# Attention scores from scaled fp16 pairs, with the inverse scale in the exponential and on the maxima

## What was changed

The rotary tables carry a factor 2^-16 for both q and k, the halves and the stack become fp16, and the inverse scale is given to the exponential as its scale. As the maxima are found in scaled scores, VectorE multiplies those of each unit by the same factor before ScalarE uses them as a bias. The factor comes from the norm of the weights, to which the biases of q and k are now added. The scaling of the rotary tables on the chip goes, and the raw weights get a buffer of their own.

```diff
+ROPE_DOWN = 2.0 ** -16
+SCORE_UP = DHEAD ** 0.5 * (X_UP * ROPE_DOWN) ** 2
...
-    halves = [sb(f"halves{i}", [P, 2, 4, SEQ], F32R) for i in range(2)]
-    stack = [sb(f"stack{h}", [P, 3, SEQ], F32R) for h in range(GROUP)]
+    halves = [sb(f"halves{i}", [P, 2, 4, SEQ], F16) for i in range(2)]
+    stack = [sb(f"stack{h}", [P, 3, SEQ], F16) for h in range(GROUP)]
-    w_raw = halves[1][:, :, :, :].rearrange("p a k s -> p (a k s)").bitcast(F32)[:, 0:NG * (4 * P + GW)]
+    w_raw = sb("aw_raw", [P, NG * (4 * P + GW)], F32)[:, :]
+    lowest = sb("lowest", [P, 2, QT, GROUP], F32)
...
                 if G == 1:
-                    pool.wait_ge(wsplit, len(w_pieces))
+                    pool.wait_ge(rlo, 2)
...
-            pool.wait_ge(roped, 2)
+            pool.wait_ge(in_rope, 16)
...
-            nc.scalar.activation(squares[:, 0:NG * (4 * P + GW)], w_raw, ACT.Square, accum_out=w_sum[:, 0:1]).then_inc(wsum, 1)
+            nc.scalar.activation(squares[:, 0:4 * NG], bqk_s[:, :, :].rearrange("p g k -> p (g k)"), ACT.Square,
+                                 accum_out=w_sum[:, 2:3]).then_inc(wsum, 1)
+            nc.scalar.activation(squares[:, 4 * NG:4 * NG + NG * (4 * P + GW)], w_raw, ACT.Square, accum_out=w_sum[:, 0:1]).then_inc(wsum, 1)
...
                     last = nc.scalar.activation(probs[u][:, cols], ps_s[:, j % 2, cols], ACT.Exp, bias=negmax[:, par, i, h:h + 1],
+                                                scale=exp_down[:, :],
                                                 accum_out=rowsum[:, par, i, h:h + 1])
...
-            act.wait_ge(in_rope, 16)
-            nc.scalar.activation(rope[:, 0, :, :, :], rope[:, 0, :, :, :], ACT.Copy, scale=rope_down[:, :]).then_inc(roped, 1)
...
-                    last = nc.vector.tensor_reduce(negmax[:, par, i, h:h + 1], ps_s[:, j % 2, cols], AX_X, ALU.max, negate=True)
-                last.then_inc(maxed, 1)
+                    last = nc.vector.tensor_reduce(lowest[:, par, i, h:h + 1], ps_s[:, j % 2, cols], AX_X, ALU.max, negate=True)
+                last.then_inc(found, 1)
+                i0, i1 = UNITS[u][0][0], UNITS[u][-1][0] + 1
+                dve.wait_ge(found, n + 1)
+                nc.vector.tensor_scalar(negmax[:, par, i0:i1, h], lowest[:, par, i0:i1, h], exp_down[:, :], None, ALU.mult).then_inc(maxed, 1)
...
-            nc.vector.tensor_scalar(rope_down[:, :], w_down, 1.0 / X_UP, None, ALU.mult).then_inc(scaled, 1)
+            nc.vector.tensor_scalar(exp_down[:, :], w_down, w_down, 1.0 / SCORE_UP, ALU.mult, ALU.mult).then_inc(scaled, 1)
...
-            rope_q = rope[:, 1, :, :, :].rearrange("p a h s -> p (a h s)")
-            nc.vector.tensor_scalar(rope_q, rope_q, rope_down[:, :], None, ALU.mult).then_inc(roped, 1)
-            dve.wait_ge(roped, 2)
+            dve.wait_ge(scaled, 2)
...
-                     for s in (np.float32(1.0), np.float32(D ** -0.5))], 1).astype(np.float32)
+                     for s in (np.float32(ROPE_DOWN), np.float32(ROPE_DOWN))], 1).astype(np.float32)
```

More of the change, by code:

```diff
@@ L137, in attention @@
     rot = sb("rot", [P, 2, 2, SEQ], F32)
-    halves = [sb(f"halves{i}", [P, 2, 4, SEQ], F32R) for i in range(2)]
-    stack = [sb(f"stack{h}", [P, 3, SEQ], F32R) for h in range(GROUP)]
+    halves = [sb(f"halves{i}", [P, 2, 4, SEQ], F16) for i in range(2)]
+    stack = [sb(f"stack{h}", [P, 3, SEQ], F16) for h in range(GROUP)]
     v_parts = sb("v_parts", [P, 2, 2, QT, GW], F16)
-    w_raw = halves[1][:, :, :, :].rearrange("p a k s -> p (a k s)").bitcast(F32)[:, 0:NG * (4 * P + GW)]
-    w_sum = sb("w_sum", [P, 2], F32)
+    w_raw = sb("aw_raw", [P, NG * (4 * P + GW)], F32)[:, :]
+    w_sum = sb("w_sum", [P, 3], F32)
     ones_f = sb("ones_f", [P, P], F32)
@@ L146, in attention @@
     down = sb("down", [P, 2], I32)
-    rope_down = sb("rope_down", [P, 1], F32)
+    exp_down = sb("exp_down", [P, 1], F32)
     o_up = sb("o_up", [P, 1], F32)
@@ L218, in attention @@
         woscaled = sem("woscaled")
-        roped = sem("roped")
         v1 = sem("v1")
@@ L223, in attention @@
         maxed = sem("maxed")
+        found = sem("found")
         expd = sem("expd")
@@ L278, in stack_head @@
                 for ab in range(2):
-                    src = halves[G % 2][HALF * h:HALF * (h + 1), ab, :, :].bitcast(F32)
-                    dst = stack[h][HALF * ab:HALF * (ab + 1), :, :].bitcast(F32)
+                    src = halves[G % 2][HALF * h:HALF * (h + 1), ab, :, :]
+                    dst = stack[h][HALF * ab:HALF * (ab + 1), :, :]
                     sp.dma_start(dst, src[:, 0:3, :]).then_inc(stacked[h], 16)
-                    low = stack[h][2 * HALF + HALF * ab:2 * HALF + HALF * (ab + 1), :, :].bitcast(F32)
+                    low = stack[h][2 * HALF + HALF * ab:2 * HALF + HALF * (ab + 1), :, :]
                     back = bass.AP(tensor=src.tensor, offset=src.offset + 3 * SEQ,
@@ L399, in k_low @@
                 pool.wait_ge(rhi, 2 * G + 1)
-                nc.gpsimd.tensor_tensor(halves[G % 2][:, :, 3, :], rot[:, 0, :, :], halves[G % 2][:, :, 0, :].bitcast(F32),
+                nc.gpsimd.tensor_tensor(halves[G % 2][:, :, 3, :], rot[:, 0, :, :], halves[G % 2][:, :, 0, :],
                                         ALU.subtract).then_inc(rlo, 1)
@@ L404, in q_low @@
                 pool.wait_ge(rhi, 2 * G + 2)
-                nc.gpsimd.tensor_tensor(halves[G % 2][:, :, 2, :], rot[:, 1, :, :], halves[G % 2][:, :, 1, :].bitcast(F32),
+                nc.gpsimd.tensor_tensor(halves[G % 2][:, :, 2, :], rot[:, 1, :, :], halves[G % 2][:, :, 1, :],
                                         ALU.subtract).then_inc(rlo, 1)
@@ L623, in q_products, with scales @@
                     op0=ALU.add, op1=ALU.mult).then_inc(qmul, 1)
-            def scales(k, norm, done, ready):
+            def scales(k, norm, done, ready, least):
                 dve.wait_ge(done, 1)
@@ L631, in scales @@
                          (n[2], n[1], 1, None, ALU.arith_shift_right, None),
-                         (n[3], n[2], 13, -1, ALU.max, ALU.mult),
+                         (n[3], n[2], least, -1, ALU.max, ALU.mult),
                          (n[4], n[3], -1, 49, ALU.mult, ALU.add),
@@ L756, in _ @@
             ln_apply(1, 0, xn, mv, rstd, ln, ln_rstd)
-            scales(0, ps_m[:, 1, 0:1], wnorm, scaling)
-            nc.vector.tensor_scalar(rope_down[:, :], w_down, 1.0 / X_UP, None, ALU.mult).then_inc(scaled, 1)
+            scales(0, ps_m[:, 1, 0:1], wnorm, scaling, 40)
+            nc.vector.tensor_scalar(exp_down[:, :], w_down, w_down, 1.0 / SCORE_UP, ALU.mult, ALU.mult).then_inc(scaled, 1)
             w_low(0)
@@ L765, in _ @@
             dve.wait_ge(in_rope, 16)
-            dve.wait_ge(scaled, 1)
-            rope_q = rope[:, 1, :, :, :].rearrange("p a h s -> p (a h s)")
-            nc.vector.tensor_scalar(rope_q, rope_q, rope_down[:, :], None, ALU.mult).then_inc(roped, 1)
-            dve.wait_ge(roped, 2)
+            dve.wait_ge(scaled, 2)
             for ab in range(2):
@@ L781, in _ @@
                 dve.wait_ge(rhi, kq + 1)
-                nc.vector.tensor_tensor(halves[0][:, :, 2 if kq else 3, :], rot[:, kq, :, :], halves[0][:, :, kq, :].bitcast(F32),
+                nc.vector.tensor_tensor(halves[0][:, :, 2 if kq else 3, :], rot[:, kq, :, :], halves[0][:, :, kq, :],
                                         ALU.subtract).then_inc(rlo, 1)
@@ L786, in _ @@
                 w_low(k)
-            scales(1, ps_s[:, 1, 0:1], wonorm, woscaling)
+            scales(1, ps_s[:, 1, 0:1], wonorm, woscaling, 13)
             nc.vector.tensor_scalar(o_up[:, :], w_up, wo_up, X_UP * V_DOWN, ALU.mult, ALU.mult).then_inc(woscaled, 1)
@@ L991, in _ @@
             turn_x(0, xn, ln, 0)
-            pe.wait_ge(wsum, 1)
-            nc.tensor.matmul(ps_m[:, 1, 0:1], ones_f[:, :], w_sum[:, 0:1], start=True, stop=True).then_inc(wnorm, 1)
+            pe.wait_ge(wsum, 2)
+            nc.tensor.matmul(ps_m[:, 1, 0:1], ones_f[:, :], w_sum[:, 2:3], start=True, stop=False)
+            nc.tensor.matmul(ps_m[:, 1, 0:1], ones_f[:, :], w_sum[:, 0:1], start=False, stop=True).then_inc(wnorm, 1)
             pe.wait_ge(wsplit, 1)
```

## The program it belongs to

```python
q = _rope((x @ Wq + bq).reshape(b, s, H, DQK).transpose(0, 2, 1, 3))
k = _rope(k.reshape(b, s, H, DQK).transpose(0, 2, 1, 3))
scores = jnp.einsum('bhqd,bhkd->bhqk', q, k) * (1.0 / np.sqrt(DQK))
scores = jnp.where(causal[None, None], scores, -jnp.inf)
probs = jax.nn.softmax(scores, axis=-1)
out = jnp.einsum('bhqk,bhkd->bhqd', probs, v)
# x = x + out @ Wo + bo, then x = x + shared(ln(x)) + expert[argmax](ln(x))
```

## Baseline

| what | before |
|---|---|
| median of 3 runs | 1041.54 us |
| time of the profiled execution | 1032.52 us |
| its span | 1030.7 us |
| TensorE matmul busy | 916.6 us (89%) |
| VectorE busy | 825.4 us (80%) |
| GpSimd busy | 784.9 us (76%) |
| ScalarE busy | 698.6 us (68%) |
| score matmuls (L916), 1024 | 259.8 us, 356 ns each |
| mask matmuls (L919), 512 | 96.3 us, 229 ns each |
| row maxima (L661), 512 | 236.2 us, 482 ns each |
| exponentials (L496), 512 | 268.8 us, 529 ns each; 113.5 us idle ahead of them, released by the maxima |
| low parts of the probabilities (L667), 384 | 228.0 us, 594 ns each |
| stack transfers | 512 of 192 KB, 4.0 us to landing |

### Profiler output for the unedited kernel

The page is one execution under the profiler, slowest core; times in us unless marked ns, Lnnn a source line. Parts: engine busy times, 40 slices in busy tenths (PEclk is TensorE's granted clock), DMA queues, the critical chain, the costliest instruction groups (busy, mean ns, idle before and its releaser), DMA issues. The chain is left out here.

```text
span 1030.7 us, 25930 instructions
## 1 busy us (share of the span) xinstructions
PE 916.6 (89%) x9149; PEld 718.6 (70%) x9149; DVE 825.4 (80%) x1735; ACT 698.6 (68%) x1870; POOL 784.9 (76%) x513
## 2 busy tenths in 40 slices
PE   3489999999999999999999999999974978699995
PEld 1367777777777777777777777777753756488884
DVE  5769889889988888998888899889876777466663
ACT  4367778877878878787888778887752655344442
POOL 3487889988988998898899889888501876547664
PEclk9589999999999999999999999999995998799998
DMA  7695656776765677765668766577714343212220
GB/s 254 135 211 115 154 124 135 171 155 151 150 145 128 147 171 157 153 151 125 137 141 178 159 148 144 126 151 153 173 38 148 109 138 116 57 43 65 65 63 7
DMA packets 71694, 136.38 MB, mean 132 GB/s; under 512 B 13168, under 2 KB 32502, under 8 KB 71312
## 3 DMA queue, kind: packets, MB, share of 16 engines
q1 hardware_dynamic: 68048, 128.39, 54.9%
q0 software_dynamic: 3520, 6.32, 2.1%
HBM read 20.85 MB, written 11.70 MB: 32 GB/s over the span
## 5 line engine op out<-in xcount | busy, mean ns | idle before, releaser
L496 ACT ACTIVATE probs<-ps_s,negmax 128x128 f32<-128x128 f32 (+3 forms) x512 | 268.8, 529 | 114.3 <-DVE negmax L661 113.5
L661 DVE TENSOR_REDUCE negmax<-ps_s 128x1 f32<-128x128 f32 (+3 forms) x512 | 236.2, 482 | 54.6 <-PE ps_s L919 52.9
L916 PE MATMUL ps_s<-stack 128*128 128x128 f32 (+3 forms) x1024 | 259.8, 356 | 15.2 <-DVE wo_lo L795 9.9
L667 DVE TENSOR_TENSOR pt_lo<-ps_pt,pt_hi 128x384 f16<-128x384 f32 (+1 forms) x384 | 228.0, 594 | 27.6 <-ACT pt_hi L504 22.7
L928 PE MATMUL ps_pt<-ident,probs 128*128 128x128 f32 x1280 | 217.9, 285 | 0.1
L942 PEld LDWEIGHTS ps_o<-v_parts,pt_hi 128*128 128x128 f16 x2560 | 145.1, 98 | 86.5 <-DVE pt_lo L667 31.9
L504 ACT CAST pt_hi<-ps_pt 128x384 f16<-128x384 f32 (+1 forms) x384 | 197.6, 515 | 2.8 <-PE ps_pt L928 2.8
L385 POOL TENSOR_TENSOR rot<-prod 128x1024 f32<-128x1024 f32 x62 | 147.3, 2375 | 67.5 <-issue 65.0
L942 PE MATMUL ps_o<-v_parts,pt_hi 128*128 128x64 f16 x2560 | 164.5, 193 | 22.0 <-DVE pt_lo L667 21.7
L370 POOL TENSOR_TENSOR prod<-k_half,rope 128x1024 f32<-128x1024 f32 x64 | 150.5, 2373 | 16.9 <-ACT k_half L475 16.9
L916 PEld LDWEIGHTS ps_s<-stack 128*128 128x128 f32 x1024 | 146.5, 194 | 16.4 <-issue 10.0
(11 more groups left out here) (186 smaller groups left out, 1987.9 us busy)
## 6 DMA issues: line engine op xcount, KB each, us to landing
stack<-halves SPq DMA_DIRECT2D x512, 192.0 KB, 4.0
w_raw<-w_experts_dram SPq DMA_DIRECT2D x8, 768.0 KB, 4.8
routed<-zero_row SPq DMA_DIRECT2D x1, 2515.5 KB, 18.8
rows<-routed SPq DMA_DIRECT2D x39, 64.5 KB, 1.9
xn<-xn_t SPq DMA_DIRECT2D x9, 256.0 KB, 4.3
xt_all<-xt SPq DMA_DIRECT2D x9, 256.0 KB, 4.1
rope<-rope_dram SPq DMA_DIRECT2D x1, 2048.0 KB, 9.4
xt_raw<-xt_all SPq DMA_DIRECT2D x8, 256.0 KB, 4.5
```

Source lines behind the costliest of these rows:

```text
L496: last = nc.scalar.activation(probs[u][:, cols], ps_s[:, j % 2, cols], ACT.Exp, bias=negmax[:, par, i, h:h + 1], accum_out=rowsum[:, par, ...
L661: last = nc.vector.tensor_reduce(negmax[:, par, i, h:h + 1], ps_s[:, j % 2, cols], AX_X, ALU.max, negate=True)
L667: nc.vector.tensor_tensor(pt_lo[u][:, :, :].rearrange("p k q -> p (k q)"), ps_pt[:, j % 2, 0:len(UNITS[u]) * P], pt_hi[u][:, :, :].rearran ...
L916: nc.tensor.matmul(ps_s[:, j % 2, cols], st[:, part, q0:q0 + P], st[:, 0, 0:w], start=(cols.start == 0 and part == 1), stop=False, skip_gr ...
```

## Expected

TensorE narrowly set the pace; VectorE would become the bound at nearly the old pace. Attention would shorten by 4 to 20 us without gaps, or change -4 to +15 us with them; with the start, likeliest -3 us: 1038 us, range 1018 to 1058.

## Timing with the edit

Slower: a run takes 12.8% more time than it did.

The changed kernel takes 1171.73 us in the median of 4 runs (1167.49 to 1176.18), against 1040.93 us for the kernel before: a ratio of 1.1284 (95% interval 1.1245 to 1.1323), about 131 us slower. The profiled execution took 1174.63 us, its span is 1172.8 us.

The account below looks back on a forecast made before the run.

Parts of the forecast that it names:

- TensorE's score matmuls get cheaper by 0.12 to 0.23 us a unit: Attention: fp16 score matmuls save TensorE 0.16 us a unit on average, about 60 us if TensorE alone mattered.
- the halved transfers bind nothing: The stack's transfers halve with fp16; they were said to bound nothing in steady work.
- VectorE becomes the bound: Attention: VectorE rises to 1.77 to 1.81 us of a 1.82 us unit, so TensorE's gain can't be taken.
- the multiply costs VectorE 0.16 to 0.2 us a unit: Attention: multiplying the maxima in each of 384 units, after waiting for VectorE's own reduction, adds 0.16 to 0.2 us.
- VectorE has 0.21 us a unit to spare: Attention: of a 1.82 us unit VectorE works 1.61 us and idles 0.21 us.
- gaps of 2 to 3%: Attention: VectorE's waits bring the unit to 1.81 to 1.86 us, a change of -4 to +15 us.
- the dense units: Where VectorE also makes q products and normalises: already bound by it, each pays the whole 0.2 us; kernel near 1055 us.
- the start gets 2 to 4 us shorter: Kernel start: the scaling of the rope table goes, worth 2 to 4 us.
- The forecast of -3 us: Whole kernel: the likeliest sum of the attention change and the shorter start, giving 1038 us.

Follow-up runs that it names:

- fp16 alone: Kernel before with halves and stack in fp16 and raw weights in their own buffer, no multiply, no scale in the exponential: 1015.55 us, ratio 0.982.

## Afterwards

### Why the prediction was wrong

I predicted 1038 us, 1018 to 1058, with 0.38 for faster and 0.32 for slower. Measured were 1171.73 us, 12.8% slower. The main cause is VectorE's multiply of two columns of maxima, which waits for a running GpSimd instruction: from 200 to 400 us it took 1.09 us on average, and where GpSimd was idle 0.23 us. All 83 of the 128 that took longer than 0.3 us ended 0.02 to 0.03 us after a GpSimd instruction. With nothing but each two-column multiply split into two of one column, the kernel took 1083.69 us, a ratio of 1.0488 instead of 1.1284.

A unit is the scores of up to four 128 x 128 blocks, 384 in the kernel and 12 in a group of four heads; VectorE multiplies its maxima. Units counted from 200 to 600 us (low parts of probabilities made in that stretch), 400 us divided by them, and VectorE's busy time divided by them:

| kernel | units | us a unit | VectorE busy a unit | idle a unit |
|---|---|---|---|---|
| before | 215 | 1.860 | 1.647 | 0.214 |
| fp16 alone | 219 | 1.826 | 1.654 | 0.173 |
| changed, one-column multiplies | 201 | 1.990 | 1.856 | 0.134 |
| the same, scale as a constant | 202 | 1.980 | 1.865 | 0.115 |
| changed | 179 | 2.235 | 2.112 | 0.122 |
| before, multiply alone | 182 | 2.198 | 2.080 | 0.117 |

Point by point:

- That TensorE's score matmuls get cheaper by 0.12 to 0.23 us a unit was right: start to start, the three units of a head went from 0.55, 0.44 and 0.55 us to 0.33, 0.33 and 0.43 us. Of the 60 us that this would be worth if TensorE alone mattered, fp16 by itself gave 17.5 us (1015.55 us beside 1033.07 us). That the halved transfers bind nothing was not tested by a run of its own.
- That VectorE becomes the bound was right too: its busy share from 200 to 400 us went from 89% to 94%, TensorE's from 97% to 83%. The pace at that bound was wrong, by the next two steps.
- That the multiply costs VectorE 0.16 to 0.2 us a unit is the step that failed, by the form of the instruction. I took the price from one-column operations at the kernel's start, when GpSimd had nothing to do, and gave it to all 384, of which 128 have two columns. For one column it nearly held: in the kernel with one-column multiplies VectorE's busy time a unit is 0.20 us above that with fp16 alone, for 1.33 multiplies a unit, so 0.15 us each. In the stretch that VectorE works through without a gap, where the wait for the reduction counts too, it was 0.22 us each (7.48 to 8.59 us for 5 multiplies, means of the groups between 100 and 700 us). The two-column form took 1.09 us on average, 0.86 us above its 0.23 us beside an idle GpSimd, and VectorE's busy time a unit went up by 0.465 us in all.
- That VectorE has 0.21 us a unit to spare, and so takes the multiply at nearly the old pace with gaps of 2 to 3%, was wrong too. With one-column multiplies the unit took 1.990 us where 1.81 to 1.86 us were forecast, with gaps of 0.134 us, 6.7%. Idle time is not spread evenly. In the units where VectorE also normalises and makes the q products it has almost none, so they paid in full: 7.48 us with fp16 alone, 8.59 us with one-column multiplies. In the rest of a group, which has 11 of its 16 one-column multiplies, idle time only fell from 2.06 to 1.41 us, and the rest grew by 1.01 us. I had named the dense units as the strongest way to the other side and priced it at 1055 us in all; with one-column multiplies the kernel took 1083.69 us beside a kernel before of 1033.07 us. What the remaining idle time waits for stays open.
- That the start gets 2 to 4 us shorter, as the rotary tables are no longer scaled, was wrong: the first maximum starts at 44.60 us, before at 44.40 us. ScalarE's 1.99 us and VectorE's 1.28 us of scaling were not what the first scores waited for.
- The forecast of -3 us is also below the middle of its own terms with gaps, which with the start run from -8 to +13 us. That is small beside the miss.
- Not in the prediction: the exponential with its scale in SBUF takes 621 ns instead of 529. The Trainium skill, page "ScalarE: Activation LUTs", section "What ACT_TABLE_LOAD costs", says that each pointer operand of one column adds about 93 ns to an activation; the trace agrees with 92 ns. At most about 5 us of the kernel's time came of it: with one-column multiplies and the scale as a constant in the instruction the kernel took 1078.39 us, with the scale in SBUF 1083.69 us, with overlapping intervals.

In points of the ratio: fp16 alone -1.8, the one-column multiplies with the wait for their reduction +6.2, the scale operand +0.5 (not clear of zero), the two-column form +8.0. Each is the difference of two kernels that ran, so the sum has to be that of the change, 12.8 (12.9 is rounding); it confirms nothing. The part of the one-column multiplies has 512 of them, where the change has 384 multiplies, so the two parts of the multiply are not what 384 unhindered ones would cost. The two-column form compares ratios to two sets of runs of the kernel before. With the two-column multiply in place no gain of fp16 is left: the kernel before with the multiply alone, fp32r kept and no scale in the exponential, had a ratio of 1.1231, and the changed kernel, with fp16 and the scale operand, 1.1284, with intervals that overlap. That run by itself shows that the multiply is enough for nearly the whole loss.

That the multiply waits for GpSimd is shown by its ends. What it waits for is not in a trace. The Trainium skill, page "SBUF — State Buffer", section "SBUF: two separate sides", says that VectorE and GpSimd share one pair of ports, which a GpSimd instruction, or one of VectorE in a two-port mode, holds exclusively and to its end while the other blocks; page "VectorE: DVE Perf Modes", section "What auto-detection actually checks", says that the engine takes a two-port mode if a single source and the destination are in SBUF and their outermost dimensions above one are both even or equal. The trace agrees with the first in all 83 long multiplies, and with the second in that two columns waited and one column never did, in 165 of 165 that ran inside a GpSimd instruction. The 8 of two columns that met GpSimd's power of four numbers did not wait, which the first rule by itself would not lead one to expect; why stays open.

### What to carry to other kernels

Price a small new instruction in the exact form it will have, and in the company it will have: the same multiply cost 0.2 us with one column and up to 2.26 us with two, because the neighbour on GpSimd was at work for most of the time. Before counting on an engine's idle time, look at where in the period it lies; the 11% that VectorE idled on average were worth little, as the stretches that already ran without a gap paid in full. And when GpSimd runs long elementwise instructions, look at small operations of VectorE from SBUF to SBUF with one source, in a chain that others wait for: here those of two columns waited for GpSimd and those of one column did not. Other widths were not tried.

### What the runs showed of the hardware

- A two-column fp32 `tensor_scalar` from SBUF to SBUF took 0.23 us beside an idle GpSimd and up to 2.26 us beside GpSimd instructions of 2.1 to 2.4 us; the wait is counted as busy time of VectorE, so the profile's busy share (85%) hides it. The sign is a small operation whose duration takes very different values.
- GpSimd's 1.02 us power over four columns did not hold it back (8 of 8, and 8 of 8 in the kernel before with the multiply alone), while its 1.04 us copy of 1024 columns did (at 446.12 us a multiply took 1.03 us and ended at 447.15; the copy ran from 446.08 to 447.12).
- GpSimd's subtraction with fp16 results took 2.13 us against 2.37 us with fp32r; its copy stayed at 1.04 us.
